# Expert stage of a fused conv + mixture-of-experts block: slots packed into 64 full tiles, 39 expert steps of 256 columns

## The chip, the cores and the metric

The kernel runs on one NeuronCore of a Trainium2 chip. The metric is the device time of one execution in microseconds (us), the median of three runs. The engines are named as the profile names them: PE is the matrix engine (PEld its weight loads), DVE the vector engine, ACT the activation engine, POOL the general engine that also issues indirect transfers, SP the engine that only issues transfers.

## The reference, cut to what matters

An image block comes first (channel norm, convolutions with per-pixel filters, three group norms) and gives `x` as 4 images of 128 channels and 32 x 32 pixels. Its pixels are then 4096 tokens of 128 numbers for a mixture of 8 experts, of which each token takes the best two. The change is in this second part alone:

```python
gate_logits = x_flat @ gate_w.T                    # 4096 x 8
topk_vals, topk_idx = jax.lax.top_k(gate_logits, K)    # K = 2
topk_w = jax.nn.softmax(topk_vals, axis=-1)
...
for e in range(E):                                 # E = 8
    h = jax.nn.gelu(x_flat @ w1[e].T + b1[e], approximate=False)   # 128 -> 512
    y = h @ w2[e].T + b2[e]                        # 512 -> 128
    out = out + comb[:, e:e + 1] * y
```

All of it is in fp32.

## The kernel before, in words

Each engine has its own program, written by hand, and runs it in the order written; semaphores alone hold the engines together. The image part takes the first part of the time and the two branches below follow it.

**Routing.** Each of the 8192 (token, choice) pairs is given a slot. Slots are sorted by expert, and each expert's slots are padded up to a whole number of tiles of 128, so that a tile belongs to one expert. There are at most `NQ = (2 * T + E * (P - 1)) // P` = 71 tiles, and all 71 are worked through. DVE computes the slot numbers, builds one-hot matrices from their tile and row numbers (L838 to L842, ACT scales one of them on L550), and 64 PE products (L1086, each with 2 x 71 columns) turn these into a list of the token that stands in each slot (`dsti`). After these products PE does 16 dummy products (`keep_busy`, L938).

**Expert stage.** For each tile q of 128 slots:

- POOL gathers its 128 token rows from DRAM into `GX` (`gather`, L416, an indirect transfer), a ring of `NR` = 8 tiles;
- PE transposes the tile (`turn`, L1094), ACT copies it to SBUF (`turned`, L556);
- DVE reads the tile's expert number into a register and copies that expert's weights, 1156 numbers per partition, from `WALL` into a ring of 4 (`take_expert`, L876);
- PE computes the first layer (`hidden`, L1101): 4 products with the weights stationary and the 128 tokens moving; ACT applies bias and gelu in 4 instructions (`gelu`, L561);
- PE computes the second layer (`output`, L1108): 4 products with the gelu output stationary and the weights moving, so that the result has a token in each partition; DVE adds the bias and writes the tile into `YS`, a ring of 8 (`finish`, L868);
- POOL scatters the 128 rows to their (token, choice) places in DRAM (`scatter`, L422). Padding slots have a place past the end, which the transfer leaves out (`bounds_check`).

POOL's order is: 7 gathers, then `gather(q)` and `scatter(q - 7)` in turn. The gather of tile q waits until PE has transposed tile q - 8, the scatter waits for DVE's `finish`. PE's order is `hidden(q)`, `turn(q + 2)`, `output(q - 1)`. An fp32 product is two MATMUL instructions in the profile, a transpose is one.

**End.** When every scatter has landed, SP and ACT load both rows of each token back, ACT and DVE weight and add them, PE transposes, DVE adds `x`, and SP writes the output.

## Time and profile before

| what | us |
|---|---|
| median of 3 runs (lowest, highest) | 419.57 (419.5, 423.59) |
| the profiled execution, own time | 420.81 |
| its span, first to last instruction | 418.9 |
| expert stage: first gather starts, last scatter issued | 178.28 to 393.71 |
| granted PE clock, mean over the span | 0.871 |

The profile is of one execution on core 0. Times inside it are counted from the span's start. "Busy" leaves out register instructions, waits and the issue of transfers by SP and ACT; POOL's indirect transfers are counted, since POOL works for as long as it writes their descriptors. In a row of the timeline the bracket at the end says how long the engine had been idle before the instruction and what ended the idle time ("issue" is nothing that the profile shows). PEclk is 1.0 at 2.4 GHz and 0.5 at 1.2 GHz.

### The profile page before, as it was taken

The page shows a single profiled execution, that of the slowest core. Times are in us where ns is not written, and L with a number is a line of the kernel's source. Part 1 is how long each engine was busy: PE and PEld are TensorE (multiplying, and loading weights), DVE is VectorE, ACT ScalarE, POOL GpSimd, SP SyncE. Part 2 cuts the span into 40 slices and gives each one's busy share as a digit, 9 for nine tenths or more (in the row PEclk, how much of TensorE's full clock was granted, in tenths as well). Part 3 has the DMA queues.
Part 4 walks back from the last instruction along what each step waited for, and adds up shares of the span by engine and source line. Part 5 has one row for each costly group of instructions (what it writes and reads, how often), then busy time and mean ns, then how long its engine had stood idle before and what let it go on. Part 6 is the DMA issues. An engine that isn't in the chain of part 4 may idle for free.

```text
span 418.9 us, 5581 instructions
## 1 busy us (share of the span) xinstructions
PE 308.5 (74%) x1879; PEld 217.7 (52%) x1879; DVE 212.2 (51%) x458; ACT 159.8 (38%) x497; POOL 236.4 (56%) x214
## 2 busy tenths in 40 slices
PE   4968999989896307997769766975597595696343
PEld 1325343533345304567659666965596585595322
DVE  3733969799557999133326332533263152243057
ACT  4433010110107786025337234633363253354272
POOL 9100658779503431076777776777777677766300
PEclk9999676969999855588989988999999899899955
DMA  8900000000000131011111111111111111111195
GB/s 333 419 2 0 2 0 0 2 0 0 0 3 0 43 108 52 0 45 39 44 42 41 51 44 41 39 50 45 40 40 50 44 40 46 45 36 38 47 365 199
DMA packets 13212, 25.47 MB, mean 61 GB/s; under 512 B 2813, under 2 KB 6910, under 8 KB 12928
## 3 DMA queue, kind: packets, MB, share of 16 engines
q0 software_dynamic: 4544, 8.86, 7.3%
q1 hardware_dynamic: 6976, 10.30, 6.9%
q10 hardware_dynamic: 1664, 5.96, 3.7%
q8 instruction: 15, 0.25, 0.2%
q14 instruction: 13, 0.11, 0.1%
HBM read 16.72 MB, written 8.85 MB: 61 GB/s over the span
## 4 chain that ended last, share of the span: by engine, by line
PE 52%; ACT 12%; DVE 12%; issue 8%; another core or an unknown queue 6%; POOL 5%; DMA 4%; DVEq 0%; SPq 0%; POOLq 0%
PE PS L1101 14%; PE PS L1108 14%; ACT MV L561 6%; PE PS L948 5%; PE PS L996 4%; PE PS L1086 4%; PE PS L982 3%; DVE PR L696 3%; ACT SCR L527 3%; PE PS L938 3%; POOL RX L362 2%; DMA SCR<-expert_rows 2%; PE PS L1043 2%; POOL expert_rows L422 2%
## 5 line engine op out<-in xcount | busy, mean ns | idle before, releaser
L561 ACT ACTIVATE MV<-PS,SCR 128x128 f32<-128x128 f32 x284 | 81.3, 371 | 115.2 <-PE PS L1101 83.7
L1108 PE MATMUL PS<-SCR,MV 128*128 128x128 f32 x568 | 83.3, 292 | 46.8 <-ACT MV L561 29.5
L416 POOL DMA_INDIRECT PR<-token_rows,dsti x71 | 79.1, 1114 | 40.8 <-issue 39.6
L1108 PEld LDWEIGHTS PS<-SCR,MV 128*128 128x128 f32 x568 | 73.2, 201 | 55.5 <-ACT MV L561 34.6
L422 POOL DMA_INDIRECT expert_rows<-PR,dsti x71 | 80.2, 1130 | 34.7 <-issue 19.8
L1101 PE MATMUL PS<-MV,SCR 128*128 128x128 f32 x568 | 79.9, 287 | 0.1
L369 POOL TENSOR_TENSOR PR<-PR 128x1024 f32<-128x1024 f32 x21 | 49.5, 2362 | 46.1 <-DVE PR L696 44.5
L1101 PEld LDWEIGHTS PS<-MV,SCR 128*128 128x128 f32 x568 | 74.0, 203 | 0.2 <-issue 0.2
L868 DVE TENSOR_TENSOR PR<-PS,SCR 128x128 f32<-128x128 f32 x71 | 20.6, 290 | 104.9 <-remote 71.4
L876 DVE COPY SCR<-WALL 128x1156 f32 x71 | 55.4, 783 | 34.0 <-DVE PR L868 23.1
L696 DVE TENSOR_TENSOR PR<-RX,PS 128x512 f32<-128x512 f32 x66 | 42.3, 678 | 10.3 <-PE PS L982 10.1
L982 PE MATMUL PS<-FT,k 72*128 72x512 f16 x72 | 29.3, 434 | 4.2 <-DVE PR L696 2.7
L948 PE MATMUL PS<-RX,WCB 128*64 128x512 f16 x144 | 25.2, 478 | 3.3 <-DVE RX L651 3.3
L556 ACT ACTIVATE MV<-PS 128x128 f32<-128x128 f32 x71 | 21.1, 297 | 16.2 <-issue 16.1
L1094 PE MATMUL PS<-prm,PR 128*128 128x128 f32 x71 | 20.8, 292 | 5.9 <-DMA PR<-token_rows,dsti 4.4
L1086 PE MATMUL PS<-PR,SCR 128*128 128x142 f16 x64 | 17.0, 444 | 10.3 <-ACT PR L550 10.3
L982 PEld LDWEIGHTS PS<-FT,k 72*128 72x128 f16 x72 | 7.7, 110 | 25.3 <-DVE PR L696 17.1
L938 PE MATMUL PS<-k 128*128 128x512 f16 x80 | 20.7, 417 | 0.0
L1128 PE MATMUL PS<-prm,PR 128*128 128x128 f32 x32 | 8.6, 433 | 14.5 <-DVE PR L901 14.3
L1086 PEld LDWEIGHTS PS<-PR,SCR 128*128 128x128 f16 x64 | 9.4, 148 | 17.9 <-ACT PR L550 10.8
L996 PE MATMUL PS<-PR,W2B 128*128 128x512 f32 x32 | 17.9, 660 | 0.0
L948 PEld LDWEIGHTS PS<-RX,WCB 128*64 128x64 f16 x144 | 7.6, 123 | 15.3 <-issue 10.4
(168 smaller groups left out, 311.1 us busy)
## 6 DMA issues: line engine op xcount, KB each, us to landing
WALL<-experts SPq DMA_DIRECT2D x1, 2312.0 KB, 19.6
WALL<-experts ACTq DMA_DIRECT2D x1, 2312.0 KB, 19.7
token_rows<-SCR SPq DMA_DIRECT2D x4, 512.0 KB, 3.2
SCR<-expert_rows SPq DMA_DIRECT2D x4, 512.0 KB, 8.5
SCR<-expert_rows ACTq DMA_DIRECT2D x4, 512.0 KB, 9.6
out<-PR SPq DMA_DIRECT2D x8, 256.0 KB, 2.2
PR<-token_rows,dsti POOLq DMA_INDIRECT x71
expert_rows<-PR,dsti POOLq DMA_INDIRECT x71
```

What stands on the lines that cost most here:

```text
L369: nc.gpsimd.tensor_tensor(SUM2[:, d % 2, :], SUM2[:, d % 2, :], product_buffer(n), ALU.add).then_inc(ring_used, 1)
L416: nc.gpsimd.indirect_dma_start(GX[:, q % NR, :], None, xr, bass.IndirectOffsetOnAxis(ap=dsti[:, 1, q:q + 1].bitcast(U32), axis=0)).then_in ...
L422: nc.gpsimd.indirect_dma_start(yr, bass.IndirectOffsetOnAxis(ap=dsti[:, 2, q:q + 1].bitcast(U32), axis=0), YS[:, q % NR, :], None, bounds_ ...
L561: last = nc.scalar.activation(GF[:, q % 2, c * P:(c + 1) * P], PS[:, 2 + q % 2, c * P:(c + 1) * P], ACT.Gelu, bias=part(q, "b1")[:, c:c + 1])
L696: nc.vector.tensor_tensor(plane(buffer[:, h * HALF:(h + 1) * HALF]), tap_view(XD, DILS[d], k, h * RH, RH), plane(bank(FB_BANK[(2 * n + h) ...
L876: nc.vector.tensor_copy(WE[:, q % 4, :], WALL[:, bass.ds(e, 1), :].rearrange("p e n -> p (e n)")).then_inc(we_ready, 1)
L948: last = nc.tensor.matmul(PS[i * (P // 2):(i + 1) * (P // 2), h, :], WCB[:, tap, d, :], tap_view(t, DILS[d], tap, h * RH, RH), start=(tap ...
L982: nc.tensor.matmul(bank(FB_BANK[g % 3]), k16_("sel")[0:8 * KK, k * P:(k + 1) * P], FT[0:8 * KK, d, h * HALF:(h + 1) * HALF], start=True, s ...
L996: nc.tensor.matmul(bank(6 + h), W2B[:, 1 + d, :], source[:, h * HALF:(h + 1) * HALF], start=False, stop=(d, what, h) == [a[1:] for a in AC ...
L1086: last = nc.tensor.matmul(bank(4, 2 * NQ), OHR[:, m, :, n % OHN], OHQ[:, m, 0:2, :, n % OHN], start=(n == 0), stop=(n == 2 * TT - 1))
L1101: last = nc.tensor.matmul(PS[:, 2 + q % 2, c * P:(c + 1) * P], part(q, "w1")[:, c * P:(c + 1) * P], XT[:, q % 4, :], start=True, stop=True)
L1108: last = nc.tensor.matmul(PS[:, 4 + q % 4, 0:C], GF[:, q % 2, c * P:(c + 1) * P], part(q, "w2")[:, c * C:(c + 1) * C], start=(c == 0), sto ...
```

## The change

The slots are no longer padded: 8192 slots fill `NQ` = 64 tiles exactly, and experts begin anywhere in them. Tokens, once transposed, all stay in SBUF (`XTA`, 128 x 8192, in `SCR`), and a step takes 256 consecutive columns of them. Each expert takes as many steps as it needs from its first slot on; a step that runs past its expert's end also computes columns of the next expert, which that expert's own steps write again later. There are at most 39 steps, and all 39 run; the ones left over repeat the last. The first column and the expert of each step are computed by DVE (14 small instructions, placed where DVE waits for the L1086 products) and read into registers, by PE and DVE for the column, by DVE for the expert. The second layer now has the weights stationary and the gelu output moving, so that its result has a channel in each partition; DVE adds the bias there and writes to `YTA` (128 x 8192, in `PRF`) at the step's column. After that PE transposes tile pairs of `YTA` back, DVE copies them to `YS`, and POOL scatters. The bias of the second layer is now one number per partition, and the copy of an expert's weights has 1029 numbers instead of 1156. The diff, cut to its core:

```diff
-NQ = (2 * T + E * (P - 1)) // P
+NQ = 2 * TT
+STEP = 2 * P
+NJ = (2 * T + E * (STEP - 1)) // STEP
...
+        NPAIR = NQ // 2
+        OLAG, WLEAD = 1, 2
+        SPILL = E - 1
+        TURN_OUT_LAG = SPILL + 2
+        AHEAD = 30
+        def turned_by(j):
+            if j < 0:
+                return 2
+            lead = 2 + min(3, j // 3) if j < 12 else max(2, 5 - (j - 8) // 4)
+            return max(turned_by(j - 1), min(NPAIR, j + 1 + lead))
...
             def gather(q):
-                if q >= NR:
-                    pool.wait_ge(xt_done, q - NR + 1)
+                if q >= NR and q % 2 == 0:
+                    pool.wait_ge(xt_done, (q - NR) // 2 + 1)
...
             def scatter(q):
-                pool.wait_ge(ys_done, q + 1)
+                if q % 2 == 0:
+                    pool.wait_ge(ys_done, q // 2 + 1)
...
-                                             YS[:, q % NR, :], None, bounds_check=2 * T - 1,
-                                             oob_is_err=False).then_inc(y_out[q % NR], 16)
+                                             YS[:, q % NR, :], None).then_inc(y_out[q % NR], 16)
...
+            def turned(k):
+                act.wait_ge(xt_done, k + 1)
+                nc.scalar.activation(XTA[:, k * STEP:(k + 1) * STEP], IN, ACT.Copy).then_inc(xtc_done, 1)
...
+            def finish(j):
+                dve.wait_ge(y_done, j + 1)
+                if j >= 1:
+                    dve.wait_ge(yt_done, j)
+                s = column(mybir.EngineType.DVE, j)
+                nc.vector.tensor_scalar(YTA[:, bass.ds(s, STEP)], second_layer(j), part(j, "b2"), None,
+                                        ALU.add).then_inc(yt_done, 1)
+            def turned_out(k):
+                s = 2 * k % NR
+                dve.wait_ge(to_done, k + 1)
+                if 2 * k >= NR:
+                    for r in (s, s + 1):
+                        dve.wait_ge(y_out[r], 16 * (2 * k // NR))
+                nc.vector.tensor_copy(YS[:, s:s + 2, :].rearrange("p r n -> p (r n)"), OUT_T).then_inc(ys_done, 1)
...
+            def turn_in(k):
+                if k >= 1:
+                    pe.wait_ge(xtc_done, k)
+                for i in range(2):
+                    q = 2 * k + i
+                    pe.wait_ge(g_in[q % NR], 16 * (q // NR + 1))
+                    last = nc.tensor.transpose(IN[:, i * P:(i + 1) * P], GX[:, q % NR, :], prm_("ident"))
+                last.then_inc(xt_done, 1)
...
+            def hidden(j):
+                pe.wait_ge(we_ready, j + 1)
+                pe.wait_ge(xtc_done, min(j + 1, NPAIR))
+                s = column(mybir.EngineType.PE, j)
                 for c in range(HC):
+                    last = nc.tensor.matmul(first_layer(j, c), part(j, "w1")[:, c * P:(c + 1) * P],
+                                            XTA[:, bass.ds(s, STEP)], start=True, stop=True)
...
+            def output(j):
+                pe.wait_ge(gelu_done, j + 1)
+                if j >= 2:
+                    pe.wait_ge(yt_done, j - 1)
                 for c in range(HC):
+                    last = nc.tensor.matmul(second_layer(j), part(j, "w2")[:, c * C:(c + 1) * C],
+                                            GF[:, j % 2, c * STEP:(c + 1) * STEP], start=(c == 0), stop=(c == HC - 1))
...
+            def turn_out(k):
+                pe.wait_ge(yt_done, min(k + SPILL + 1, NJ))
+                if k >= 1:
+                    pe.wait_ge(ys_done, k)
+                for i in range(2):
+                    q = 2 * k + i
+                    last = nc.tensor.transpose(OUT_T[:, i * P:(i + 1) * P], YTA[:, q * P:(q + 1) * P], prm_("ident"))
...
+            for j in range(NJ + OLAG):
+                if j < NJ:
+                    hidden(j)
+                if j >= OLAG:
+                    output(j - OLAG)
+                if 0 <= j - TURN_OUT_LAG < NPAIR:
+                    turn_out(j - TURN_OUT_LAG)
+                if j < NJ:
+                    for k in range(turned_by(j - 1), turned_by(j)):
+                        turn_in(k)
```

A pass of this loop is called iteration j below, and a pair is two tiles, 256 slots.

The start of POOL's part of the expert stage, before; `PR` holds the gathered tiles and the results, `token_rows` and `expert_rows` are in DRAM:

```order
L416 DMA PR<-token_rows,dsti 128x128 [waits rows_out3,gather_ready,rows_out2,rows_out0,rows_out1]
L416 DMA PR<-token_rows,dsti 128x128 x7
L422 DMA expert_rows<-PR,dsti 8192x128 [waits scatter_ready,ys_done]
L416 DMA PR<-token_rows,dsti 128x128 [waits xt_done]
L422 DMA expert_rows<-PR,dsti 8192x128 [waits ys_done]
```

The same engine now, at the place where the first scatter comes, after 31 gathers; `RX` holds the gathered tiles and the results:

```order
L445 DMA RX<-token_rows,dsti 128x128
L445 DMA RX<-token_rows,dsti 128x128 [waits xt_done]
L452 DMA expert_rows<-RX,dsti 8192x128 [waits scatter_ready,ys_done]
L445 DMA RX<-token_rows,dsti 128x128
L452 DMA expert_rows<-RX,dsti 8192x128
L445 DMA RX<-token_rows,dsti 128x128 [waits xt_done]
L452 DMA expert_rows<-RX,dsti 8192x128 [waits ys_done]
```

The first scatter has moved from behind 8 gathers to behind 31, every second transfer has lost its wait, and 30 scatters stand at the end with no gather between them.

PE in the middle of the expert stage, one step before; `MV` holds the transposed tokens and the gelu outputs, `SCR` the expert's weights, `PR` the gathered tiles:

```order
L1101 MATMUL PS<-MV,SCR 128x128 [waits xtc_done,we_ready]
L1101 MATMUL PS<-MV,SCR 128x128 x3
L1094 MATMUL PS<-prm,PR 128x128 [waits g_in6]
L1108 MATMUL PS<-SCR,MV 128x128 [waits gelu_done]
L1108 MATMUL PS<-SCR,MV 128x128 x3
```

One iteration now; `ati` holds the steps' columns, `SCR` the transposed tokens, `RX` the weights and the gathered tiles, `PRF` the results of the second layer:

```order
L353 TENSOR_LOAD ati [waits xtc_done,we_ready]
L1149 ISA
L1149 MATMUL PS<-SCR,RX 128x256 x4
L1158 MATMUL PS<-MV,RX 128x256 [waits yt_done,gelu_done]
L1158 MATMUL PS<-MV,RX 128x256 x3
L1169 MATMUL PS<-prm,PRF 128x128 [waits ys_done,yt_done]
L1169 MATMUL PS<-prm,PRF 128x128
L1141 MATMUL PS<-prm,RX 128x128 [waits g_in4,xtc_done]
L1141 MATMUL PS<-prm,RX 128x128 [waits g_in5]
```

A register load has come ahead of the first layer, the products are twice as wide, transposes of results have come in, and the transposes of tokens now stand behind the second layer and wait for ACT's copy of the pair before.

## Rows read from the trace of the kernel before

**Rows 1.** The page's first part: busy time, share of the span, instructions.

```profile
PE 308.5 (74%) x1879; PEld 217.7 (52%) x1879; DVE 212.2 (51%) x458; ACT 159.8 (38%) x497; POOL 236.4 (56%) x214
```

**Rows 2.** Busy time by engine in the expert stage; after POOL: PEclk, DMA share, GB/s.

```profile
core 0: us, PE busy (x) PEld busy (x) DVE busy (x) ACT busy (x) POOL busy (x), PEclk, DMA share, GB/s
178.20:393.80 215.60, 160.63 (x1219) 146.66 (x1217) 75.10 (x142) 92.71 (x355) 159.33 (x142) 0.95 0.15 42
```

**Rows 3.** Groups of POOL's instructions in that stretch: busy, mean ns, idle ahead, what ended it.

```profile
L422 POOL DMA_INDIRECT expert_rows<-PR,dsti x71 | 80.2, 1130 | 34.7 <-issue 19.8 <-DVE PR L868 9.3 <-PE PS L1094 3.2
L416 POOL DMA_INDIRECT PR<-token_rows,dsti x71 | 79.1, 1114 | 40.8 <-issue 39.6 <-PE PS L1094 0.9 <-DVE PR L868 0.3
```

**Rows 4.** Timeline of POOL, with two DVE copies: start us, us.

```profile
178.28 1.19 POOL L416 DMA_INDIRECT PR<-token_rows,dsti  x1 [19.49 <-issue]
...
183.82 0.95 POOL L416 DMA_INDIRECT PR<-token_rows,dsti  x1 [0.30 <-issue]
...
253.08 1.02 POOL L422 DMA_INDIRECT expert_rows<-PR,dsti  x1 [0.30 <-issue]
...
254.40 0.98 POOL L416 DMA_INDIRECT PR<-token_rows,dsti  x1 [0.31 <-issue]
...
259.34 0.76 DVE L876 COPY SCR<-WALL 128x1156 f32 x1 [0.47 <-issue]
...
259.75 1.24 POOL L422 DMA_INDIRECT expert_rows<-PR,dsti  x1 [1.15 <-remote]
...
263.08 1.29 POOL L422 DMA_INDIRECT expert_rows<-PR,dsti  x1 [0.30 <-DVE PR L868]
...
263.50 0.76 DVE L876 COPY SCR<-WALL 128x1156 f32 x1 [0.48 <-DVE PR L868]
...
392.73 0.98 POOL L422 DMA_INDIRECT expert_rows<-PR,dsti  x1 [0.51 <-issue]
```

**Rows 5.** The chain that ended last, around 266 and 276 us: start us, us, what.

```profile
265.86 0.89 PE PS L1108 x8
266.75 0.89 PE PS L1101 x8
267.64 0.11 PE PS L1094
...
276.26 3.44 DMA PR<-token_rows,dsti
```

**Rows 6.** Timeline from 278 to 284 us: two gelus, a first and a second layer.

```profile
278.85 1.14 ACT L561 ACTIVATE MV<-PS,SCR 128x128 f32<-128x128 f32 x4 [3.08 <-PE PS L1101]
...
281.05 1.06 PE L1101 MATMUL PS<-MV,SCR 128*128 128x128 f32 x8
...
282.51 1.14 ACT L561 ACTIVATE MV<-PS,SCR 128x128 f32<-128x128 f32 x4 [2.34 <-PE PS L1101]
...
283.70 1.16 PE L1108 MATMUL PS<-SCR,MV 128*128 128x128 f32 x8 [1.49 <-issue]
```

**Rows 7.** The chain in the image part: fp32 products of 512 columns.

```profile
106.10 5.20 PE PS L996 x12
```

**Rows 8.** Groups of DVE and ACT that show time against width.

```profile
L876 DVE COPY SCR<-WALL 128x1156 f32 x71 | 55.4, 783 | 34.0 <-DVE PR L868 23.1 <-issue 10.9
L868 DVE TENSOR_TENSOR PR<-PS,SCR 128x128 f32<-128x128 f32 x71 | 20.6, 290 | 104.9 <-remote 71.4 <-PE PS L1108 28.4 <-issue 5.0
L911 DVE TENSOR_TENSOR PR<-PS,X 128x512 f32<-128x512 f32 x8 | 5.0, 677 | 0.0
L556 ACT ACTIVATE MV<-PS 128x128 f32<-128x128 f32 x71 | 21.1, 297 | 16.2 <-issue 16.1
L481 ACT ACTIVATE MV<-PS 128x512 f32<-128x512 f32 x8 | 4.3, 592 | 6.7 <-PE PS L948 6.7
```

**Rows 9.** The chain ahead of the expert stage: the last one-hot copy and the routing products.

```profile
158.03 1.14 ACT PR L550
159.22 17.03 PE PS L1086 x64
```

More of the change, by code:

```diff
@@ L64, in _cols @@
                     ("w3", C), ("ident", P), ("avg", P), ("group", P), ("fold", 4 * KK), ("iota8", E),
-                    ("iotaq", NQ), ("row1", 1)):
+                    ("count", NJ), ("row", 1)):
         COLS[name] = (at, at + n)
@@ L99, in shape_constants @@
     put("iota8", np.arange(E))
-    put("iotaq", np.arange(NQ))
-    put("row1", np.arange(1, P + 1)[:, None])
+    put("count", np.arange(1, NJ + 1))
+    put("row", np.arange(P)[:, None])
     c16 = np.zeros((P, NC16), np.float16)
@@ L316, in accumulated, with part, first_layer, second_layer @@
             return 2 + [a[1:] for a in ACCUMULATE].index((d, what, 1))
-        TLEAD, OLAG = 2, 1
-        WLEAD = 2
-        SLAG = 7
-        def part(q, name):
-            a, b = WX[name]
-            return WE[:, q % 4, a:b]
+        NPAIR = NQ // 2
[8 more added lines that the diff above has]
+            return max(turned_by(j - 1), min(NPAIR, j + 1 + lead))
+        def part(j, name):
+            a, b = WX[name]
+            return WE[:, j % NWE, a:b]
+        def first_layer(j, c):
+            at = (c % 2) * STEP
+            return PS[:, 2 + 2 * (j % 2) + c // 2, at:at + STEP]
+        IN, OUT_T = PS[:, 0, 0:STEP], PS[:, 1, 0:STEP]
+        def second_layer(j):
+            return PS[:, 6 + j % 2, 0:STEP]
+        def column(engine, j):
+            return nc.values_load(ati[0:1, 1, j:j + 1], engines=(engine,), min_val=0, max_val=2 * T - 1,
+                                  skip_runtime_bounds_check_because="a step begins at a slot of its expert")
         def load_outputs(engine, b, h):
@@ new lines, in _ @@
+            chain(nc.vector.tensor_tensor(size, ends, begin, ALU.subtract))
+            chain(nc.vector.tensor_scalar(e8i[:, 0, :], size, float(STEP - 1), None, ALU.add))
+            chain(nc.vector.tensor_scalar(e8i[:, 1, :], e8i[:, 0, :], 8, None, ALU.arith_shift_right))
+            chain(nc.vector.tensor_copy(nst, e8i[:, 1, :]))
+            chain(nc.vector.tensor_tensor_scan(tend, nst, nst, 0.0, ALU.add, ALU.max))
+            chain(nc.vector.scalar_tensor_tensor(short, nst, -float(STEP), size, ALU.mult, ALU.add))
@@ new lines, in _ @@
+            step = at[:, 0, :]
+            chain(nc.vector.tensor_scalar(step, prm_("count"), tend[:, E - 1:E], -1.0, ALU.min, ALU.add))
+            past, gone = (ge[:, v, :].rearrange("p (q e) -> p q e", e=E) for v in range(2))
+            chain(nc.vector.tensor_tensor(past, step.unsqueeze(2).to_broadcast([P, NJ, E]),
+                                          tend.unsqueeze(1).to_broadcast([P, NJ, E]), ALU.is_ge))
+            chain(nc.vector.tensor_tensor(gone, past, short.unsqueeze(1).to_broadcast([P, NJ, E]), ALU.mult))
@@ L851, in _ @@
+            chain(nc.vector.tensor_reduce(at[:, 1, :], past, AX_X, ALU.add))
+            chain(nc.vector.tensor_reduce(at[:, 2, :], gone, AX_X, ALU.add))
+            nc.vector.tensor_scalar(ati[:, 0, :], at[:, 1, :], float(E - 1), None, ALU.min).then_inc(steps_done, 1)
+            nc.vector.scalar_tensor_tensor(ati[:, 1, :], step, float(STEP), at[:, 2, :], ALU.mult, ALU.add).then_inc(steps_done, 1)
             dve.wait_ge(dest_done, 1)
-            chain(nc.vector.tensor_copy(dst[:, 0, :], PS[:, 4, NQ:2 * NQ]))
@@ L881, in _ @@
             for b in range(B):
                 dve.wait_ge(rows_out[b], 16)
-            for q in range(WLEAD):
-                take_expert(q)
-            for q in range(NQ + OLAG):
-                if q + WLEAD < NQ:
-                    take_expert(q + WLEAD)
-                if q >= OLAG:
-                    finish(q - OLAG)
+            for j in range(WLEAD):
+                take_expert(j)
+            for j in range(NJ + OLAG):
+                if j >= OLAG:
+                    finish(j - OLAG)
+                if 0 <= j - TURN_OUT_LAG < NPAIR:
+                    turned_out(j - TURN_OUT_LAG)
+                if j + WLEAD < NJ:
+                    take_expert(j + WLEAD)
@@ L891, in _ @@
+            for k in range(NJ + OLAG - TURN_OUT_LAG, NPAIR):
+                turned_out(k)
             dve.wait_ge(gates_done, 2)
@@ L1110, in output @@
                 last.then_inc(y_done, 1)
-            for q in range(TLEAD):
-                turn(q)
-            for q in range(NQ + OLAG):
-                if q < NQ:
-                    hidden(q)
-                if q + TLEAD < NQ:
-                    turn(q + TLEAD)
-                if q >= OLAG:
-                    output(q - OLAG)
+            def turn_out(k):
[5 more added lines that the diff above has]
+                    last = nc.tensor.transpose(OUT_T[:, i * P:(i + 1) * P], YTA[:, q * P:(q + 1) * P], prm_("ident"))
+                last.then_inc(to_done, 1)
@@ L1122, in _ @@
+            for k in range(NJ + OLAG - TURN_OUT_LAG, NPAIR):
+                turn_out(k)
             for b in range(B):
```

136 lines of the change are left out of this document (55 added, 81 removed).

## The prediction, made before the changed kernel ran

> **What bounds the kernel now.** I read the page's busy shares first [rows 1]. They name PE at 74% and POOL at 56%, but they average over stages, so the next view is the busy time in the expert stage alone [rows 2]: 215.4 us from the first gather to the end of the last scatter, PE busy 160.6, POOL 159.3, ACT 92.7, DVE 75.1, clock 0.95. The two are level, and busy time does not tell which of them is the limit. The groups do [rows 3]: POOL issues 71 gathers and 71 scatters, 159.3 us together, and of its idle time most ends with "issue", that is, it waited for nobody. The timeline shows what that is [rows 4]: ahead of a transfer stand 0.30 us even where POOL had no one to wait for, and a transfer takes 0.98 us as a gather and 1.02 as a scatter, or around 1.25 where DVE copies weights at the same time (the scatter at 263.08 beside the copy at 263.50). So POOL's stage adds up as 71 x (0.98 + 1.02) = 142.0, 141 gaps of 0.30 = 42.3, the rest of the busy time, 159.3 - 142.0 = 17.3, which is 0.24 for each of the 71 copies, and what idle time is left, 34.7 + (40.8 - 19.5) - 42.3 = 13.7, real waits. That is 215.3. **POOL bounds the stage** with 94% of it, and PE costs the 13.7.
>
> PE runs in two gaits. The chain shows a step at 0.89 + 0.89 + 0.11 = 1.89 us [rows 5]. At other times a step takes 3.66, the distance between two gelus in rows 6: PE stands 1.49 until a gelu is done, and the gelu at 282.51 began only when PE had passed on to later work. The mean step is 215.4 / 71 = 3.03, so PE is fast whenever POOL has given it tiles.
>
> **POOL's part of the change.** 64 gathers and 64 scatters are 64 x 2.00 = 128.0, with 127 gaps 38.1, together 166.1. The copies go from 71 to 39 and from 1156 to 1029 numbers: 39 x 0.24 x 0.89 = 8.3. POOL's floor is 174.4, against 201.6 before (both without waits). The missing bounds check I cost at nothing: the checked scatter is only 0.04 longer than the unchecked gather, so at most 64 x 0.04 = 2.6 are in it.
>
> POOL yields to a copy that DVE makes from SBUF to SBUF; the rows show 0.24 us per copy of 0.78. The Trainium skill ("SBUF — State Buffer", Who interferes with whom) says that DVE in its two-port mode and POOL lock each other out for a whole instruction; by that the 39 copies would cost 39 x 0.70 = 27 instead of 8.3, and the measured 0.24 decides. The same section lets an operand in PSUM off. The two new DVE instructions (`finish`, `turned_out`, 71 in all) read PSUM; the nearest rows are `finish` now, which also reads PSUM, and the copy; they bound the cost by 0 and 71 x 0.24 = 17. I take 0, as `finish` is the nearer row.
>
> **PE's part.** Eight instructions of 128 columns take 0.89, so 0.111 each; of 512 columns 5.20 / 12 = 0.433 [rows 7]. In between, 256 columns take 0.111 + 0.322 / 3 = 0.218, and a layer 8 x 0.218 = 1.75. An iteration is 3.50 for the layers and 0.44 for four transposes, 3.94 in all; 39 of them with 128 transposes need 136.5 + 14.1 = 150.6 at full clock, where 71 x 1.89 = 134.2 stood before. PE gets 12% more to do and POOL 14% less, so the order of the work now decides. I follow it in three stretches.
>
> *Until the first scatter.* Hidden(0) needs four gathers (5.5 us, 178.28 to 183.82 in rows 4), their landing, two transposes and ACT's copy. Landing: in rows 5 the gather begun at 276.26 took 3.44 until it had landed, of which POOL's part is 0.98 to 1.25, so 2.2 to 2.5; I take 2.2. Start: 8.3. The first scatter needs turn_out(0), which stands in iteration 9: 10 first layers and 9 second ones, 33.3, 11 pairs of tokens turned in, 2.4, and three iterations with two pairs, where the second waits about 0.5 for ACT's copy, 1.5. A copy of 256 columns out of PSUM takes DVE 0.290 + 0.387 / 3 = 0.42 and ACT 0.40 [rows 8]; with these the first scatter starts 46.3 after the first gather. POOL has its 31 gathers done by 31 x 1.28 + 9 x 0.21 = 41.6. PE bounds this stretch, by nearly 5 us.
>
> *Gathers and scatters in turn.* To the end of the last gather POOL issues 33 of each: 33 x 2.60 = 85.8 and 17 copies 3.6, so 89.4, 5.3 per pair. PE needs 3.94 per pair; POOL bounds it. End: 135.7.
>
> *Scatters alone.* 31 x 1.32 + 9 x 0.21 = 42.8 for POOL. PE has 9 first and 10 second layers left, 33.3, 22 transposes, 2.4, with landing ahead, DVE and the last two scatters behind, 6.3: 42.0. Both end near 178.5.
>
> To these 178.5 come costs that lie on PE in the first and third stretch, about 72 us. The clock of 0.95 [rows 2]: 72 x 0.053 = 3.8. The register load in each first layer: no row shows one on PE. DVE has one ahead of each weight copy and stands 0.48 there [rows 4]; PE can have it done while earlier products run, which makes it 0. The bounds are 0 and 20 x 0.48 = 9.6 and I take 3, nearer to nothing, since PE's rows show no gap between groups that are ready [rows 5]. Waits of the kind that were 13.7 of 215: I take 6, bounded by 0 and by the rivals below. The stage is then 178.5 + 3.8 + 3 + 6 = 191.3, **24.1 less**.
>
> **Cover.** ACT's gelu of 256 columns: (592 - 297) / 384 ns per column more, four times 128, is 0.39 more than 1.14, so 1.53, plus 0.40 for a copy, 1.9 of 3.94. It runs beside output(j - 1); if that cover fails it is the second gait. DVE: 0.42 + 0.48 + 0.42 + 0.70 + 0.48 = 2.5 of 3.94. In its queue `turned_out` waits for scatters, and behind it stand take_expert(j + 2) and the next `finish`, so POOL can hold PE through DVE when it is more than four pairs behind; that is the middle stretch, where POOL is the bound anyway.
>
> **Ahead of the stage.** The routing products lose 14 of 142 columns: 17.03 [rows 9] goes to between 15.35 (by width) and 17.03; I take 0.75 off. ACT's one-hot copy, 1.14, and one DVE instruction less give 0.3. The new step arithmetic, some 14 DVE instructions of 0.2 to 0.5, lies under those 17 us of products. Sum 1.1. The end is unchanged: the output loads still follow the last scatter.
>
> **The rivals.**
>
> *The slow gait carries over.* Its 3.66 us are gelu 1.14, second layer 0.89, first layer 0.89, transpose 0.11 and 0.63 of signals [rows 5, 6]. Now it is 1.53 + 1.75 + 1.75 + 0.44 + 0.63 = 6.10 against 3.94. The place is ACT's wait for the first layer. Before, the mean of 3.03 amounts to a share of slow steps of (3.03 - 1.89) / (3.66 - 1.89) = 64%. With the same share 39 steps average 5.32, 207.6, plus 13 for start and end: 220.6, **5 more than now** and with what is saved ahead 423.7; with every step slow 251, a time of 454. From a mean step of 5.2 on, a share of 58%, the change loses. For it: slow steps came while POOL issued without a pause, which is so in all of the first 36 us here. Against it: fast steps followed whenever POOL had paused (1.15 idle at 259.75, then the 1.89 steps of rows 5), and where PE is the bound, as in the two outer stretches, POOL must pause at every pair. Chance 0.09, of which 0.07 for shares of over 64%, where it is slower by more than 1%.
>
> *PE bounds all of it.* The register load costs its upper bound, 9.6 instead of 3, the waits 13.7 as before instead of 6: 14 more, 408.4. The Trainium skill ("DMA: Bandwidth & Descriptors", Latency and other measured facts) gives such a load a floor of about 600 ns, which would make it 20 x 0.6 = 12 on the path; no row here shows it on PE. Chance 0.18.
>
> *POOL alone bounds it.* None of the added costs come: 178.5, 12.8 less than forecast, 381.6. For it: before, POOL was 94% of its stage. Against it: PE is level in two of three stretches. Chance 0.10.
>
> *The change spends what it saves* (the DVE reads of PSUM hold POOL as the copy does): 17 more, 411; I count it in the second rival's chance.
>
> *Little is left of it*: a slow share of 50 to 64%, which is within 1%: 0.07, with the 0.02 left above.
>
> **How the numbers follow.** The profiled execution took 420.81, 1.2 above the median of 419.57. 24.1 + 1.1 = 25.2 off it is 395.6, on the scale of the median **394.4**, chance 0.58 within some 387 to 402. The range takes in POOL alone (381.6, in part) and PE's bounds (408 to 411): 383 to 412. This kernel's measurement tells 1%, some 4.2 us, from no change. Faster by more: 0.58 + 0.18 + 0.10 = 0.86; within: 0.07; slower: 0.07.
>
> **What would show it.** Right: transfers of POOL again near 0.98 and 1.02, in all 128 of them, and 0.30 between; first scatter 45 to 50 after the first gather; a first layer of eight instructions in 1.75; POOL without waits between the first scatter and the last gather; the last gather near 140, the stage near 191. Wrong: gaps on PE ahead of each first layer (the register), gelus that start later than 1 us after their first layer in the outer stretches (the slow gait), transfers of 1.2 and more beside `finish` (the port). A POOL that is idle for more than 25 us in the stage would overturn the forecast.

## Result and profile after

The changed kernel takes **411.33 us** (median of 10 runs, 407.02 to 413.19) against 420.4 (median of 10, 418.77 to 423.59): a ratio of 0.9757, interval 0.9716 to 0.9799. That is 9 us less where 25 were forecast. The ratios here leave out executions in a slower state, and as the profiled execution of the changed kernel, at 414.27, was in that state, what is read from it is held against e1 below, profiled at 409.99. Its span is 412.4. From before to after the span lost 6.5 us, of which the expert stage lost 6.8 (215.4 to 208.6), the part ahead of it 0.3 (first gather at 178.01, [rows 4] had 178.28), and the end gained 0.6.

The busy shares and the three stretches of the stage (first gather, first scatter, end of the last gather, end of the last scatter), to be read beside [rows 1, 2]:

```profile
PE 321.4 (78%) x1424; PEld 213.3 (52%) x1424; DVE 194.9 (47%) x427; ACT 139.2 (34%) x330; POOL 204.7 (50%) x200
```

```profile
core 0: us, PE busy (x) PEld busy (x) DVE busy (x) ACT busy (x) POOL busy (x), PEclk, DMA share, GB/s
178.01:233.30 55.29, 47.19 (x199) 36.86 (x198) 12.97 (x22) 21.13 (x55) 31.11 (x31) 0.90 0.13 37
233.30:330.60 97.30, 79.71 (x341) 63.22 (x339) 23.14 (x48) 29.91 (x78) 67.44 (x66) 0.89 0.14 45
330.60:386.63 56.03, 47.63 (x226) 40.48 (x226) 18.72 (x40) 21.58 (x56) 30.32 (x31) 0.94 0.11 37
178.01:386.63 208.62, 174.52 (x764) 140.56 (x762) 54.83 (x110) 72.62 (x188) 128.88 (x128) 0.91 0.13 41
```

POOL's work came out as forecast, and a little better: 128.9 us busy, with 127 gaps of 0.30 a floor of 167.0 (174.4 forecast). But it stood idle for another 208.6 - 167.0 = 41.6 us, and PE, busy 174.5, was not the limit either. The clock fell from 0.95 to 0.91. POOL's groups, to be read beside [rows 3], say for whom it waited:

```profile
L452 POOL DMA_INDIRECT expert_rows<-RX,dsti x64 | 64.2, 1004 | 50.5 <-DVE RX L907 32.0 <-issue 18.5
L445 POOL DMA_INDIRECT RX<-token_rows,dsti x64 | 64.7, 1010 | 47.0 <-issue 35.9 <-PE PS L1141 5.8 <-remote 5.3
```

32.0 us went to `turned_out` (L907), which itself waits for PE. PE in full swing, in the last stretch, shows its pace, 3.68 from one first layer to the next (366.21, 369.89):

```profile
366.21 1.89 PE L1149 MATMUL PS<-SCR,RX 128*128 x8
367.94 1.89 PE L1158 MATMUL PS<-MV,RX 128*128 128x256 f32 x8
369.67 0.38 PE L1169 MATMUL PS<-prm,PRF 128*128 128x128 f32 x2
369.89 1.89 PE L1149 MATMUL PS<-SCR,RX 128*128 x8
```

In the middle stretch it looks otherwise. First PE, then ACT in the same 20 us:

```profile
272.71 1.89 PE L1149 MATMUL PS<-SCR,RX 128*128 x8
274.44 1.89 PE L1158 MATMUL PS<-MV,RX 128*128 128x256 f32 x8
279.60 0.41 PE L1169 MATMUL PS<-prm,PRF 128*128 128x128 f32 x2 [3.27 <-issue]
282.20 0.69 PE L1141 MATMUL PS<-prm,RX 128*128 128x128 f32 x2 [2.19 <-ACT SCR L585]
282.75 3.77 PE L1149 MATMUL PS<-SCR,RX 128*128 x8
287.68 3.77 PE L1158 MATMUL PS<-MV,RX 128*128 128x256 f32 x8 [1.16 <-ACT MV L590]
```

```profile
271.14 1.57 ACT L590 ACTIVATE MV<-PS,RX 128x256 f32<-128x256 f32 x4 [2.98 <-issue]
281.76 0.38 ACT L585 ACTIVATE SCR<-PS 128x256 f32<-128x256 f32 x1 [9.05 <-remote]
286.06 1.57 ACT L590 ACTIVATE MV<-PS,RX 128x256 f32<-128x256 f32 x4 [3.91 <-remote]
```

The first layer begun at 272.71 ended at 274.60. Its gelu began at 286.06, with ACT idle for 9.05 and 3.91 us on the way: **11.5 us late**. PE then stands until 279.60, and when it goes on its layers take 3.77 instead of 1.89: the clock has gone to the lower of its two levels. POOL was issuing all that time, from 252.48 on with one break of 1.35, and stopped at 285.11, 0.9 us ahead of the late gelu:

```profile
277.95 0.97 POOL L445 DMA_INDIRECT RX<-token_rows,dsti  x1 [0.30 <-issue]
280.27 0.99 POOL L452 DMA_INDIRECT expert_rows<-RX,dsti  x1 [1.35 <-issue]
281.56 0.97 POOL L445 DMA_INDIRECT RX<-token_rows,dsti  x1 [0.30 <-issue]
282.84 0.99 POOL L452 DMA_INDIRECT expert_rows<-RX,dsti  x1 [0.30 <-issue]
284.14 0.97 POOL L445 DMA_INDIRECT RX<-token_rows,dsti  x1 [0.30 <-issue]
288.91 0.99 POOL L452 DMA_INDIRECT expert_rows<-RX,dsti  x1 [3.80 <-DVE RX L907]
```

The trace also records when each semaphore was counted up, and that gives a measure: **lateness**, the time from the end of the instruction that signals to the count. Not every count is recorded, and each is set against the last instruction with that signal that ended before it, so the lateness given is the least it can be. In the stage, ACT's and DVE's signals are never later than 0.02 us. Of PE's 118 recorded ones 30 are later than 0.5, mean 1.15, the worst 11.4. Ahead of the stage, where POOL adds tiles, PE's 111 recorded signals of three lines are all on time (at most 0.02). The kernel before had the same: of 199 signals of PE in its stage 99 are late, mean 1.18.

Two theories follow. **Theory 1**: while POOL issues one transfer behind the other, PE's signals are held; PE, ACT, DVE and at last POOL wait for them, and the clock falls. **Theory 2**: PE's own new work (the register, 256 columns, waits for tiles) is what the forecast lacked, and POOL has no part in it.

### The profile page after: what moved, and what is told of

Same layout as the page of the kernel before. It is cut to its first block, busy times and chain, and to the rows that moved or that the text cites. A ratio compares the mean times of both kernels' runs of the same rounds, so it can differ in the third digit from the quotient of the medians.

```text
span 412.4 us, 4476 instructions
## 1 busy us (share of the span) xinstructions
PE 321.4 (78%) x1424; PEld 213.3 (52%) x1424; DVE 194.9 (47%) x427; ACT 139.2 (34%) x330; POOL 204.7 (50%) x200
## 4 chain that ended last, share of the span: by engine, by line
PE 48%; DVE 16%; another core or an unknown queue 10%; issue 8%; ACT 7%; POOL 5%; DMA 4%; DVEq 1%; POOLq 0%; ACTq 0%
PE PS L1149 13%; PE PS L1158 12%; PE PS L991 4%; PE PS L1039 4%; PE PS L1129 4%; DVE PRF L725 4%; PE PS L1025 3%; DMA SCR<-expert_rows 2%; POOL RX L391 2%; ACT MV L590 2%; PE PS L1086 2%; POOL expert_rows L452 1%; ACT SCR L556 1%; PE PS L1141 1%
## 5 line engine op out<-in xcount | busy, mean ns | idle before, releaser
L452 POOL DMA_INDIRECT expert_rows<-RX,dsti x64 | 64.2, 1004 | 50.5 <-DVE RX L907 32.0
L445 POOL DMA_INDIRECT RX<-token_rows,dsti x64 | 64.7, 1010 | 47.0 <-issue 35.9
L590 ACT ACTIVATE MV<-PS,RX 128x256 f32<-128x256 f32 x156 | 61.2, 476 | 77.8 <-PE PS L1149 50.3
L1149 PE MATMUL PS<-SCR,RX 128*128 x312 | 83.4, 414 | 3.5 <-issue 1.9
L1158 PE MATMUL PS<-MV,RX 128*128 128x256 f32 x312 | 79.8, 402 | 7.0 <-issue 3.6
L398 POOL TENSOR_TENSOR PRF<-PRF 128x1024 f32<-128x1024 f32 x21 | 49.5, 2362 | 46.8 <-DVE PRF L725 45.1
L1158 PEld LDWEIGHTS PS<-MV,RX 128*128 128x128 f32 x312 | 62.7, 203 | 18.5 <-ACT MV L590 4.9
L1149 PEld LDWEIGHTS PS<-SCR,RX 128*128 128x128 f32 x312 | 60.9, 205 | 14.7 <-issue 6.6
L725 DVE TENSOR_TENSOR PRF<-RX,PS 128x512 f32<-128x512 f32 x66 | 41.8, 677 | 6.8 <-PE PS L1025 6.6
L915 DVE COPY RX<-WALL 128x1029 f32 x39 | 27.5, 709 | 1.1 <-issue 1.0
L1169 PE MATMUL PS<-prm,PRF 128*128 128x128 f32 x64 | 12.8, 283 | 6.6 <-issue 4.2
```

The lines of the kernel that those rows point to most:

```text
L398: nc.gpsimd.tensor_tensor(SUM2[:, d % 2, :], SUM2[:, d % 2, :], product_buffer(n), ALU.add).then_inc(ring_used, 1)
L445: nc.gpsimd.indirect_dma_start(GX[:, q % NR, :], None, xr, bass.IndirectOffsetOnAxis(ap=dsti[:, 1, q:q + 1].bitcast(U32), axis=0)).then_in ...
L452: nc.gpsimd.indirect_dma_start(yr, bass.IndirectOffsetOnAxis(ap=dsti[:, 2, q:q + 1].bitcast(U32), axis=0), YS[:, q % NR, :], None).then_in ...
L590: last = nc.scalar.activation(GF[:, j % 2, c * STEP:(c + 1) * STEP], first_layer(j, c), ACT.Gelu, bias=part(j, "b1")[:, c:c + 1])
L725: nc.vector.tensor_tensor(plane(buffer[:, h * HALF:(h + 1) * HALF]), tap_view(XD, DILS[d], k, h * RH, RH), plane(bank(FB_BANK[(2 * n + h) ...
L915: nc.vector.tensor_copy(WE[:, j % NWE, :], WALL[:, bass.ds(e, 1), :].rearrange("p e n -> p (e n)")).then_inc(we_ready, 1)
```

## Experiments

Each was timed beside the kernel before on its chip, so ratios are compared. The first columns: PE's signals in the profile of that run, their mean lateness, how many are over 0.5 us late; the stage runs from the first gather to the end of the last scatter.

| run | recorded | mean late, us | over 0.5 | stage, us | ratio to before (interval) |
|---|---|---|---|---|---|
| before | 199 | 1.18 | 99 | 215.4 | 1 |
| after | 118 | 1.15 | 30 | 208.6 | 0.976 (0.972 to 0.980) |
| e1 fixed places | 123 | 1.27 | 38 | 205.6 | 0.973 (0.967 to 0.980) |
| e2 short lead | 117 | 1.03 | 38 | 203.3 | 0.954 (0.947 to 0.961) |
| e3 plain gathers | 129 | 0.01 | 0 | 164.0 | 0.862 (0.856 to 0.868) |
| e4 pause of 8 | 113 | 0.28 | 21 | 205.8 | 0.960 (0.952 to 0.969) |
| e5 more signals | 311 | 0.89 | 80 | 209.1 | 0.971 (0.966 to 0.977) |
| e6 fewer signals | 64 | 1.05 | 18 | 218.2 | 0.990 (0.986 to 0.994) |
| e7 before, plain gathers | 211 | 0.01 | 0 | 143.3 | 0.812 (0.807 to 0.816) |
| e8 later second layer | 124 | 1.11 | 31 | 226.1 | 1.010 (1.006 to 1.014) |
| e9 spare transfers | 124 | 0.72 | 8 | 198.5 | 0.958 (0.948 to 0.968) |
| e10 short lead, lag 34 | 118 | 0.53 | 23 | 215.0 | 1.000 (0.996 to 1.004) |
| e11 shortest lead | 131 | 0.12 | 4 | 241.2 | 1.058 (1.049 to 1.067) |
| e12 spare, in fours | 109 | 0.27 | 7 | 175.7 | 0.904 (0.899 to 0.910) |
| e13 fill of 0.4 | 118 | 1.12 | 31 | 200.3 | 0.939 (0.933 to 0.945) |
| e14 fill of 1 | 109 | 0.15 | 13 | 196.4 | 0.939 (0.934 to 0.945) |
| e15 fill of 1, lag 34 | 113 | 0.50 | 30 | 195.4 | 0.936 (0.930 to 0.943) |
| e16 fill every 8 | 118 | 1.28 | 40 | 207.3 | 0.962 (0.956 to 0.969) |

**Is it PE's register? e1.**

```diff
-                s = column(mybir.EngineType.PE, j)
+                s = min(j, NPAIR - 1) * STEP
```

> The first layer reads fixed columns (256 times the step's number) instead of the register's, so the sums are of other tokens; everything else stays. Theory 1 (PE's signals arrive late while POOL issues transfers without a pause, and the register load on PE is nearly free): the layers that run back to back already follow each other at 3.67 us, so at most the 1.9 us that PE stands ahead of first layers with 'issue' go: 408 to 412, late signals as before. Theory 2 (PE's own new work, the register load in it, is what the forecast lacked): 39 loads at up to 0.48 us go, 392 to 403.

0.973 against 0.976, and the interval of the one holds that of the other. The register load on PE costs nothing that can be measured, and the late signals stay: 38 of 123, mean 1.27. Theory 2 loses its first candidate.

**Is it POOL? e3, and e7 for the kernel before.** SyncE (SP) issues the gathers, as plain copies of rows in their order:

```diff
+            for q in range(NQ):
+                if q >= NR and q % 2 == 0:
+                    sp.wait_ge(xt_done, (q - NR) // 2 + 1)
+                sp.dma_start(GX[:, q % NR, :], xr[q % (T // P) * P:(q % (T // P) + 1) * P, :]).then_inc(g_in[q % NR], 16)
...
-            for q in range(NQ + AHEAD):
-                if q < NQ:
-                    gather(q)
+            for q in range(AHEAD, NQ + AHEAD):
```

> SyncE issues the 64 gathers as plain copies of 128 rows in their order (so other rows meet the experts), with the same bytes and the same waits; POOL is left with the 64 scatters. Theory 1: POOL pauses between scatters, no signal of PE is late by more than 0.5 us after the start, an iteration takes 3.67 to 3.95, the stage 165 to 175 us instead of 208.6, time 367 to 378. Theory 1b (PE's signals are late because PE issues without a pause, or because of the transfers' bytes): the late signals stay and the stage is 195 to 209. Theory 2: iterations stay long with no late signals, stage 195 to 209.

> The kernel before with its 71 gathers issued by SyncE as plain copies of 128 rows in order (other rows meet the experts), POOL left with the 71 scatters. Theory 1: no signal of PE is late, every step takes about 1.89 us or, where POOL's scatter with its gap of 1.32 is not the limit, near it: stage 142 to 160 in place of 215.4, ratio 0.82 to 0.87. If the kernel before had slow steps of another cause, a good part of them stays: stage over 170, ratio over 0.89.

Both as Theory 1 had it (e3's stage 1 us shorter than its range, e7's ratio a little better). Not one signal is late, and the clock is at 0.98 and 0.99 throughout e3's stage:

```profile
core 0: us, PE busy (x) PEld busy (x) DVE busy (x) ACT busy (x) POOL busy (x), PEclk, DMA share, GB/s
174.77:219.80 45.03, 42.48 (x202) 33.92 (x200) 12.76 (x23) 21.30 (x55) 0.00 (x0) 0.98 0.19 53
219.80:338.78 118.98, 112.19 (x566) 97.83 (x565) 41.36 (x88) 51.94 (x133) 61.47 (x64) 0.99 0.16 51
```

This is the same amount of PE work, on other tokens, with the same waits and bytes: 164.0 us instead of 208.6. It also gives the two kernels' PE by itself: 143.3 before, 164.0 after. The change made PE's part 21 us longer and POOL's floor 35 us shorter. And e7 shows how little is enough: through most of its stage POOL issues one scatter behind the other, but with 0.67 between them instead of 0.30, and none of PE's 211 recorded signals is late:

```profile
212.87 1.23 POOL L429 DMA_INDIRECT expert_rows<-PR,dsti  x1 [0.67 <-issue]
214.76 1.24 POOL L429 DMA_INDIRECT expert_rows<-PR,dsti  x1 [0.67 <-issue]
```

But e3 halves POOL's work too. So POOL got work back that nobody waits for: **e9** (34 gathers into a spare place, where e3's POOL stood idle) and **e12** (the same, in fours).

```diff
+            for q in range(34):
+                if q >= 8:
+                    pool.wait_ge(spare_in[q % 8], 16 * (q // 8))
+                    pool.sem_inc(pool_held, 1)
+                nc.gpsimd.indirect_dma_start(MV[:, 1, q % 8 * C:(q % 8 + 1) * C], None, xr, bass.IndirectOffsetOnAxis(
+                    ap=dsti[:, 1, q:q + 1].bitcast(U32), axis=0)).then_inc(spare_in[q % 8], 16)
```

e12 adds to it:

```diff
+                if q % 4 == 3:
+                    pool.wait_ge(spare_in[q % 8], 16 * (q // 8 + 1))
+                    pool.sem_inc(pool_held, 1)
```

> The kernel of the plain gathers (e3, 367.4 us; other rows meet the experts), in which POOL stood idle until its first scatter; now POOL issues 34 gathers there whose rows nobody reads, into spare places, about 43.5 us without a pause, and then its scatters. No engine waits for them. Theory 1, 'held': signals of PE that end more than 6 to 8 us into this run are held, some by over 10 us, PE and its clock fall back, the first scatter comes 8 to 35 us later than in e3, time 375 to 402. If the late signals came from POOL's transfers being waited for (a chain of waits between PE and POOL) and not from their issue, nothing changes: 365 to 371.

> As e9, the same 34 gathers that nobody reads; after every fourth POOL waits until it has landed, 8 pauses of 1.2 to 2 us, which puts POOL's first scatter some 8 to 14 us later than in e3. Theory 1, 'held': runs of four are too short for a signal to be held, so PE goes on at its pace, all signals within 0.5 us, and the time is within 367 to 374, some 30 us less than e9 though POOL does the same transfers in more time. If it is the number of transfers or their bytes that keeps PE's signals, the time stays near e9's: 390 to 405.

e9 has a ratio of 0.958 (403.71 us) where e3 had 0.862 (367.38). ACT's rows (L602 the gelus, L597 the copies of transposed tiles) show PE's signals held through POOL's run, which lasts from 177.15 to 219.6:

```profile
187.13 1.57 ACT L602 ACTIVATE MV<-PS,RX 128x256 f32<-128x256 f32 x4 [1.69 <-remote]
195.64 0.38 ACT L597 ACTIVATE SCR<-PS 128x256 f32<-128x256 f32 x1 [6.94 <-remote]
216.62 1.57 ACT L602 ACTIVATE MV<-PS,RX 128x256 f32<-128x256 f32 x4 [20.60 <-remote]
225.09 0.38 ACT L597 ACTIVATE SCR<-PS 128x256 f32<-128x256 f32 x1 [6.90 <-remote]
```

ACT waits 20.6 us for one signal, one is 28.3 us late, and PE's layer at 218.24 waited 17.8 us. None of the transfers has anything to do with PE. In e12 POOL issues the same ones with eight breaks of 2.4 to 4.0 us: 379.48, ratio 0.904, and none of the signals in that part is late. It missed its 367 to 374, since POOL then began its scatters late (first one at 238.87, e3 219.80) and issued 14 transfers in a row, 12 of them scatters, in and behind which seven signals were late again. So it is neither the number of transfers nor their bytes nor a chain of waits, but **the unbroken run of POOL's issues**. This much is shown.

**Does each signal cost? e5 and e6.** e5 adds signals to both layers; e6 does without two of the four in most iterations, and for that puts the transposes of tokens ahead of those of results on PE.

```diff
                     last = nc.tensor.matmul(...)
+                    if c < HC - 1:
+                        last.then_inc(unheard, 1)
```

```diff
-                last.then_inc(y_done, 1)
+                if not turns_in(j + OLAG):
+                    last.then_inc(y_done, 1)
...
-                dve.wait_ge(y_done, j + 1)
+                if turns_in(j + OLAG):
+                    dve.wait_ge(xt_done, turned_by(j + OLAG))
...
-                dve.wait_ge(to_done, k + 1)
+                j = k + TURN_OUT_LAG
+                if j + 1 < NJ:
+                    dve.wait_ge(h_done, j + 2)
...
-                if 0 <= j - TURN_OUT_LAG < NPAIR:
-                    turn_out(j - TURN_OUT_LAG)
                 if j < NJ:
                     for k in range(turned_by(j - 1), turned_by(j)):
                         turn_in(k)
+                if 0 <= j - TURN_OUT_LAG < NPAIR:
+                    turn_out(j - TURN_OUT_LAG)
```

> Six of the eight products in every pair of layers that signalled nobody now also count up a semaphore that nobody waits for: 234 signals of PE more in the stage, beside 142. Theory 1 in its form 'rate' (while POOL issues, PE's signals pass, but only at some rate, so they queue up): the useful signals stand behind the useless ones, mean lateness goes from 1.15 to over 2.5 us, time over 430. In its form 'held' (they are held while POOL issues and come through together as soon as it pauses, whatever their number): as the changed kernel, a ratio of 0.97 to 0.985 to the kernel before.

> PE sends two signals per iteration in place of four: the second layer's is left out where a transposition into the tiles follows (VectorE waits for that one's signal, 0.4 us later), and that of the transposition out is left out (VectorE waits for the next first layer's, 1.8 us later). Form 'rate': mean lateness falls to about half, ratio 0.93 to 0.96. Form 'held': lateness as it was, ratio 0.965 to 0.985.

234 signals more changed nothing (0.971). The Trainium skill ("TensorE: Matmul & The Clock Gate", The cost: per-tile semaphore tail) puts a signal of each product at about 26 ns, one behind the other; by that the 234 would be an estimated 6 us, and no such cost appears. Fewer signals (0.990, above both forms' range) left the lateness at 1.05, and POOL's scatters waited 46.5 us for `turned_out` instead of 32.0; how much of that is the later signals and how much PE's new order is not shown. "Rate" is out by e5: the signals are held, whatever their number.

**Where in POOL's run is a signal held?** The changed kernel, e1, e2, e4, e5, e6 and e8 together, by the time from the start of the run (transfers with under 0.8 us between) to the end of PE's instruction: within 6 us 13 of 411 signals are late by over 0.5; at 6 to 8 us 21 of 68; at 8 to 10 us 27 of 55; at 10 to 12 us 23 of 40; from 12 us on 120 of 135; the other 52 late ones end between two runs. 178 of the 256 late ones come through between two runs, half of them within 1.8 us of the last transfer's end.

**Break the runs by waits: e2, e4, e10, e11; give PE more slack: e8.** e2's gathers wait for the pair two places back (e11: one place; e10: as e2, with `AHEAD = 34`):

```diff
-                if q >= NR and q % 2 == 0:
-                    pool.wait_ge(xt_done, (q - NR) // 2 + 1)
+                if q >= 4 and q % 2 == 0:
+                    pool.wait_ge(xt_done, (q - 4) // 2 + 1)
```

e4 waits after every eighth transfer until it has landed:

```diff
+                if issued[0] % 8 == 0:
+                    pool.wait_ge(landed[q % NR], 16 * (q // NR + 1))
```

e8 moves the second layer one iteration later, with a third buffer for gelu's results:

```diff
-        OLAG, WLEAD = 1, 2
+        OLAG, WLEAD = 2, 2
...
-        TURN_OUT_LAG = SPILL + 2
+        TURN_OUT_LAG = SPILL + 3
...
             def hidden(j):
                 pe.wait_ge(we_ready, j + 1)
+                if j >= 2:
+                    pe.wait_ge(gelu_done, j - 1)
```

> POOL's gathers wait until the pair two places back has been transposed (now four places back), so POOL stops sooner when a signal of PE is late. Theory 1: POOL pauses within two pairs of a late signal, the signals come through, none is later than some 4 us, PE's clock stays up: the stage shrinks from 208.6 to between 185 and 198 us, time 388 to 401. Theory 2 (PE is the bound by its own work): POOL's lead is of no use to it, so 409 to 413; slower, up to 420, if the shorter lead makes PE wait for landings.

> After every eighth transfer POOL waits until that transfer has landed, about 1.2 us, 16 times. Theory 1: the late signals come through in these pauses, so none stays late for longer than 11 us and most are on time; the pauses add up to 19 us on POOL, which has 41 us to spare: stage 185 to 205, time 388 to 408. Theory 2: nothing gained, 411 to 425.

> The second layer of a step runs two iterations behind its first layer instead of one (a third buffer for gelu's results, the transposition out one iteration later), so a gelu whose signal comes late by up to 3.6 us, 1.9 before, holds nobody. Theory 1: part of PE's waits for gelus goes and with it dips of its clock, ratio 0.945 to 0.965. Theory 2 (PE's own work): 0.97 to 0.98, or one iteration more at the end, 0.98 to 0.99.

> As e2, with the first scatter behind 35 gathers instead of 31 (the scatters lag the gathers by 34). By the forecast's sums without late signals POOL's work is spread better: first stretch 46 to 50 us, middle 75 to 85, last 45 to 50, ratio 0.925 to 0.945. By 'held' the longer run of gathers and the longer row of scatters without a pause cost part of it: ratio 0.945 to 0.97.

> A pair of gathers waits until the pair just ahead has been transposed, so POOL pauses at least at every fourth transfer in the middle and never issues for more than some 6 us without a pause. 'Held': hardly a signal is late by over 0.5 us (under 10 in 100, mean under 0.3); POOL's pauses cost 10 to 15 us in the middle, PE is closer behind the gathers and the last stretch shrinks to 44 to 49: stage 188 to 200, ratio 0.925 to 0.95. Theory 2 (lateness is no cost of its own): the lost lead costs, ratio 0.96 to 1.0.

e2 won 2% (0.954) with a stage of 203.3, above its range; e4 won 1.5%: its lateness fell to 0.28, but its pauses took 2.0 to 2.5 us instead of 1.2, some 1.75 more than a gap, and with 16 of them POOL's own sum is 130.7 + 38.1 + 28 = 196.8 of the 205.8. e8, e10 and e11 missed. e8 takes 1% longer than the kernel before (1.010), with lateness as it was: slack of this kind does not help, and why its stage grew by 17.5 us is not shown. e11 has hardly a late signal (0.12) and still loses 8%: POOL and PE now wait for each other's last pair, POOL's gathers 65.1 us for transposes and PE's transposes 44.2 us for gathers. Held signals are not the only price; a cure by waits pays with them. e10 lost in the same way all that e2 had won: its lateness is lower (0.53 against 1.03), but its gathers wait 35.8 us for transposes (e2: 11.5), PE waits 22.1 us for `turned_out` (e2: 3.8), and `turned_out` 58.0 us for scatters, which stand behind those gathers in POOL's order.

**Break the runs by work: e13 to e16.** POOL sets a spare place to zero (a fill) after every so many transfers; e14:

```diff
+            def fill():
+                issued[0] += 1
+                if issued[0] % 6 == 0:
+                    chain(nc.gpsimd.memset(MV[:, 1, 0:1024], 0.0))
```

(e13: after every fourth, 400 numbers; e15: e14 with `AHEAD = 34`; e16: after every eighth, 1024 numbers.)

> After every fourth transfer POOL sets 400 numbers of a spare place to zero, some 0.4 us of its own work, so 0.8 to 1.0 us between transfers there instead of 0.30; 32 times, 16 to 22 us more on POOL. If a signal is held only while POOL issues transfers, and its other work lets signals through, and so short a break is enough: mean lateness under 0.3, stage 188 to 200, ratio 0.925 to 0.955. If POOL has to stand still, or for longer (the pauses in which signals came through were of 1.2 us and more): lateness near 1, and POOL's longer time on top, ratio 0.975 to 1.01.

> After every sixth transfer POOL sets 1024 numbers to zero, about 1 us, so some 1.4 us between transfers there, 21 times, 24 to 28 us more on POOL. If POOL's own work lets signals through: mean lateness under 0.3, stage 192 to 205, ratio 0.94 to 0.965. If POOL has to stand still: lateness near 1, ratio 0.985 to 1.02.

> e14 with the first scatter behind 35 gathers instead of 31. In e14 hardly a signal is held and the middle stretch (99.8 us) is POOL's own sum, 66 transfers with gaps and 11 fills. If the forecast's way of adding up stretches holds once signals come through, 29 pairs in the middle take some 87 to 90, the first stretch 50 to 53, the last 47 to 51: stage 185 to 194 instead of 196.4, ratio 0.91 to 0.935. If the order of transfers holds PE up in another way (as in e10): ratio 0.94 to 0.98.

> e14 with a fill after every eighth transfer instead of every sixth: 16 fills, 6 to 9 us less on POOL, but runs of about 10 us, in which signals that end after the first 6 to 8 us are held. By the share of late signals by place in a run (about half of those that end 8 to 10 us into one): mean lateness 0.3 to 0.6, time within 1% of e14, ratio 0.93 to 0.955. If length of runs does not matter, only the number of fills: ratio 0.915 to 0.93.

21 fills of 0.97 us, useless work on the engine with the most to do, make the kernel 3.7% faster than the changed one (0.939 against 0.976). In e14 the mean lateness is 0.15 and none is over 1.8. So POOL need not stand still; it must not issue. With runs of eight (e16) lateness is back at 1.28 and the ratio at 0.962, above its range: the length of the run counts. The rate of transfers does not explain it: undisturbed, e13 issues 4 in some 5.6 us, e14 6 in 8.7 and e16 8 in 11.4, about 0.7 per us in all three. But length is not all. e15, with e14's runs of six, has a mean of 0.50, and in e15 and e16 16 of 74 and 14 of 55 signals that end within 6 us of a break are late: a fill does not always let through all that is held. e13's breaks of 0.7 us behind every fourth transfer let no more signals through (1.12), where e7's gaps of 0.67 behind every one held none. And e13 is as fast as e14, so mean lateness is no measure of time by itself. Both stay open.

e15 is the fastest version, 0.936, though not told apart from e14. Its POOL waits for other engines for some 3.7 us in all (2.1 and 1.6 below); the rest of the idle time is gaps and 17.7 us ahead of the stage:

```profile
L452 POOL DMA_INDIRECT expert_rows<-RX,dsti x64 | 64.7, 1011 | 23.6 <-issue 17.3 <-POOL MV L461 4.1 <-DVE RX L917 2.1
L445 POOL DMA_INDIRECT RX<-token_rows,dsti x64 | 63.3, 989 | 41.3 <-issue 34.3 <-POOL MV L461 5.4 <-PE PS L1151 1.6
L461 POOL MEMSET MV<- 128x1024 f32 x21 | 20.4, 972 | 0.0
```

128.0 of transfers, 20.4 of fills and 47.2 of gaps and those waits are its 195.4 us (the rows are rounded). POOL bounds the stage there, as the forecast wanted it.

## Why the prediction missed

- **POOL's floor** (174.4): right in kind, 7.4 too high: 167.0. Away from copies a gather takes 0.96 and a scatter 0.98 in the mean, 0.02 and 0.04 less than taken, the gaps 0.30. The copies cost 128.9 - 64 x 0.96 - 64 x 0.98 = 4.7, forecast 8.3; that is 0.12 for each of 39, of 0.71 us each, where the Trainium skill's rule ("SBUF — State Buffer", Who interferes with whom) would have made it an estimated 27; the measurement decides.
- **PSUM reads of DVE**: right. The 20 transfers beside `finish` or `turned_out` without a copy took 0.96 (gathers) and 0.98 (scatters) in the mean, as alone. That agrees with the same section of the Trainium skill, by which a DVE instruction with at most one SBUF input, outside the two-port modes, does not contend with POOL.
- **PE's pace**: right. An iteration with four transposes takes 3.89 in e14 where no signal is late (first layers at 239.91 and 243.80), forecast 3.94; a layer follows the other after 1.73.
- **The register** (3, bounds 0 and 9.6): e1 shows no cost; the trace has 1.9 us of "issue" ahead of L1149 in all. The 39 loads on PE's queue take 0.30 us in the median (0.295 to 0.487), and at full swing they are done beside the layer ahead: one at 368.18, beside the layer of 367.94. The estimated 12 us by the Trainium skill's floor of about 600 ns ("DMA: Bandwidth & Descriptors", Latency and other measured facts) do not appear, and here the load itself is shorter than that floor; the measurement decides.
- **Ahead of the stage**: 0.3 less, forecast 1.1.
- **The three stretches**: 55.3, 97.3 and 56.0 instead of 46.3, 89.4 and 42.8, together 30.1 over the 178.5, where 12.8 were added. **The step that failed is the sum's "Waits of the kind that were 13.7 of 215: I take 6"**, and with it the clock's 3.8. The same waits, 13.7 of POOL's time before, are 41.6 after. For the clock: ten layers of the trace took 2.4 to 3.8 instead of 1.89, 14.7 us more in sum, after PE had stood waiting; some of that lies beside POOL's work. Of the prediction's own signs of being wrong, the late gelu came true in an outer stretch too: in the first one the gelu of the layer that ended at 194.70 was signalled at 197.84.
- **Why they were sized too small**: the rival of the slow gait had the right condition (slow steps while POOL issues without a pause), and was set aside with "POOL must pause at every pair" where PE is the bound. It does not: its ring lets it issue 8 transfers ahead, and its first run has 14, 17.5 us long, in or just behind which four signals are held, by up to 4.8 us. In the middle it issues 24 with one break of 1.35, and a POOL that waits for nobody is the very condition. The rival was priced by a share of PE's steps; what the runs show goes by the length of POOL's runs, so the share of slow steps before, from which its 5.32 us a step came, was no measure for the changed kernel.
- The sign was right, and 411.3 lies within 383 to 412, but by luck: the range went up so far for the register (408.4) and the port (411), and neither cost appears. What brought the time there is POOL's idle time of 41.6 beside its gaps, over the 25 named as the mark that overturns the forecast.

## What to carry to other kernels

An engine's floor, as a sum of durations and gaps, bounds a stage only as long as the others keep up: look first at when signals arrive, not only at when instructions end, and at what the waiting engine's neighbours were doing then. Here a slow gait that was seen in the trace of before needed one cheap experiment (take the gathers off POOL, e7) ahead of a forecast built on POOL's sum. Where POOL issues indirect transfers while PE must signal others, try to break its row after some six transfers; in this kernel useless work (0.939) did it better than waits (0.954 and 0.960).

## What was not expected of the hardware

- PE's signals, and only PE's, come late while POOL issues indirect transfers back to back: in the seven kernels counted together 3% of those within 6 us of a run's start and 89% of those after 12 us; one in e9 by 28.3 us. ACT's and DVE's are within 0.02 us all along, and PE's were on time beside POOL's additions of 2.36 us.
- Whether the signal alone is held or the product itself ends late is not shown, since ends of products are modelled. PE's next groups do start meanwhile: at 274.44, 279.60, 282.20 and 282.75, while the signal of the layer begun at 272.71 was counted at 286.04. Nor is it shown what PE and POOL share there.
- The transfers themselves do not queue up: the last recorded of a gather's 16 counts comes 1.25 to 1.6 us after POOL is done with it, in the worst stretches too; one of the 64 took 2.3.
